# Max over incoming edges in a graph network: one running-max chain per partition against two half chains, and one counting pass against two

## The diff under test

- Each partition's window is split into two halves of 782 edges. Even steps work on the first half, odd steps on the second, so a step's running maximum comes from the step two before, and its semaphore wait is for that one. The ring holds two halves of 23 rows; a group's store writes two pieces for each partition.
- The 46 steps of a round form six groups (8, 8, 8, 8, 8, 6) in place of seven.
- The mask's two instructions and the count stand at separate steps of the chain and are ordered by semaphores in place of drains. The pass that counts the entries equal to the node is gone; whether a node has edges is found once, at the end, by subtracting from each node's edge sum that of the node before, which two small matrix products with shifted identities bring into place.
- The mending of runs that cross a border works on 256 half windows: two gathers and two stores by indirect DMA, four transposes in place of two each time, scans over 256 in place of 128.

```diff
 LASTP = ((0, CUT), (CUT, CW - CUT - (NP - N)))
 HW = CW // 2
 
-NG = 7
-GS = (7, 7, 7, 7, 6, 6, 6)
+NG = 6
+GS = (8, 8, 8, 8, 8, 6)
 GO = tuple(sum(GS[:g]) for g in range(NG + 1))
 STEPS = GO[NG]
 ROUNDS = 34
@@ -51,6 +51,9 @@
 PG = ROUNDS - 2
 LEAD = 21
 Q = WIN // 4
+HALF = WIN // 2
+HSTEPS = STEPS // 2
+W2 = 2 * P
 SLOT0, SLOTW = STEPS, 29
...
-        first_len = fine[:, 500:501]
-        dst0 = fine[:, 501:502]
-        dstz = fine[:, 502:503]
-        dstn = fine[:, 503:504]
+        first_len = fine[:, 500:502]
+        dst0 = fine[:, 502:504]
+        dstz = fine[:, 504:505]
+        dstn = fine[:, 505:506]
...
-                    dve.tensor_copy(dst0, dst_i[:, 0:1])
+                    dve.tensor_copy(dst0[:, 0:1], dst_i[:, 0:1])
+                    dve.tensor_copy(dst0[:, 1:2], dst_i[:, HALF:HALF + 1])
+                    dve.drain()
+                    dve.memset(pen[:, HALF:HALF + 1], 1.0)
                     dve.drain()
                     dve.tensor_scalar(pen[:], pen[:], NEG, None, ALU.mult)
                     dve.drain()
...
-                    dve.tensor_scalar(junk[:], tab[:, :, 0:Q], dst0, None, ALU.is_equal, ALU.add, accum_out=first_len)
+                    for h in range(2):
+                        dve.tensor_scalar(junk[h][:, 0:2, :], tab[:, 2 * h:2 * h + 2, 0:Q], dst0[:, h:h + 1], None,
+                                          ALU.is_equal, ALU.add, accum_out=first_len[:, h:h + 1])
                     dve.drain()
...
+
+        w = sub(places["oh"], ("tailT", KC * W2 * 4), ("scan", KC * W2 * 4), ("fix", 2 * C * 4), ("rowx", 3 * W2 * 4))
+        assert w["rowx"] + 3 * W2 * 4 <= places["part"]
+        tailT = plan.at("tailT", [P, KC, W2], F32, w["tailT"])
+        scan = plan.at("scan", [P, KC, W2], F32, w["scan"])
+        fix = plan.at("fix", [P, 2, C], F32, w["fix"])
+        rowx = plan.at("rowx", [P, 3, W2], F32, w["rowx"])
+        fixi = plan.at("fixi", [P, 2], I32, p2["fixi"])
+        ahead = plan.at("ahead", [P, P], F32, p2["junk"] + 3136)
+        wrap = plan.at("wrap", [P, P], F32, p2["junk"] + 3136 + P * 4)
...
         def run_rows(step, n):
 
-            return runs[N:, :].rearrange("(p w) n -> p (w n)", w=WIN)[:, bass.ds(step * C, n * C)]
+            return runs[N:, :].rearrange("(p h s) n -> p h (s n)", h=2, s=HALF)[:, :, step * C:(step + n) * C]
+
+        def ring_rows(a, n):
+
+            return ring[:].rearrange("p (h a) n -> p h (a n)", h=2)[:, :, a * C:(a + n) * C]
+
+        def edge(i, k):
+
+            return (k % 2) * HALF + HSTEPS * i + k // 2
+
+        def row_of(k):
+
+            return (k % 2) * HSTEPS + k // 2
 
...
@@ -610,8 +635,9 @@
                         for k in range(GO[g], GO[g + 1]):
                             if i and (k - GO[g]) % 4 == 0:
                                 pool.wait_ge(s_ch, STEPS * i + k - LEAD)
-                            pool.indirect_dma_start(ring[:, k, :], None, runs[0:N, :],
-                                                    bass.IndirectOffsetOnAxis(ap=src_i[:, STEPS * i + k:STEPS * i + k + 1], axis=0)
+                            e = edge(i, k)
+                            pool.indirect_dma_start(ring[:, row_of(k), :], None, runs[0:N, :],
+                                                    bass.IndirectOffsetOnAxis(ap=src_i[:, e:e + 1], axis=0)
                                                     ).then_inc(s_g[g], 16)
...
             def _(sp):
                 def store(i, g):
                     wait(sp, s_ch, STEPS * i + GO[g + 1])
-                    sp.dma_start(run_rows(STEPS * i + GO[g], GS[g]),
-                                 ring[:, GO[g]:GO[g + 1], :].rearrange("p s n -> p (s n)")).then_inc(s_st[g], 16)
+                    sp.dma_start(run_rows(HSTEPS * i + GO[g] // 2, GS[g] // 2), ring_rows(GO[g] // 2, GS[g] // 2)).then_inc(s_st[g], 16)
...
+                with nc.allow_non_contiguous_dma(reason="255 single elements, once"):
+                    sp.dma_start(rowi[0:1, 0:W2 - 1], bass.AP(io["dst"].tensor, HALF - 1, [[0, 1], [HALF, W2 - 1]])).then_inc(s_row, 16)
+                    sp.dma_start(rowi[0:1, W2:2 * W2 - 1], bass.AP(io["dst"].tensor, HALF, [[0, 1], [HALF, W2 - 1]])).then_inc(s_row, 16)
...
             @block.vector
             def _(dve):
                 def chain(i, k):
+
+                    n, e, at = STEPS * i + k, edge(i, k), row_of(k)
                     if k in GO:
                         dve.wait_ge(s_g[GO.index(k)], gathered(i, GO.index(k)))
-                    if STEPS * i + k:
-                        dve.wait_ge(s_ch, STEPS * i + k)
-                    before = k - 1 if k else (0 if i == 0 else STEPS - 1)
-                    dve.scalar_tensor_tensor(out=ring[:, k, :], in0=ring[:, before, :],
-                                             scalar=pen[:, STEPS * i + k:STEPS * i + k + 1], in1=ring[:, k, :],
+                    if n >= 2:
+                        dve.wait_ge(s_ch, n - 1)
+                    before = at - 1 if k >= 2 else (at if i == 0 else at + HSTEPS - 1)
+                    dve.scalar_tensor_tensor(out=ring[:, at, :], in0=ring[:, before, :], scalar=pen[:, e:e + 1], in1=ring[:, at, :],
                                              op0=ALU.add, op1=ALU.max).then_inc(s_ch, 1)
 
-                def choose(t):
-                    dve.tensor_scalar(sel[:], iof[:], w_from[:, t:t + 1], None, ALU.is_ge)
-                    dve.drain()
+                def choose_from(t):
+                    if t:
+                        dve.wait_ge(s_count, t)
+                    dve.tensor_scalar(sel[:], iof[:], w_from[:, t:t + 1], None, ALU.is_ge).then_inc(s_from, 1)
+
+                def choose_upto(t):
+                    dve.wait_ge(s_from, t + 1)
                     dve.scalar_tensor_tensor(out=sel[:], in0=iof[:], scalar=w_upto[:, t:t + 1], in1=sel[:],
                                              op0=ALU.is_lt, op1=ALU.mult).then_inc(s_sel, 1)
 
-                def count(t):
+                def count_below(t):
                     dve.wait_ge(s_win, t + 1)
-                    dve.tensor_scalar(junk[:], ps[:, 0:4, 0:Q], nodef[:, t:t + 1], None, ALU.is_le, ALU.add, accum_out=cnt[:, 0, t:t + 1])
-                    dve.drain()
-                    dve.tensor_scalar(junk[:], ps[:, 0:4, 0:Q], nodef[:, t:t + 1], None, ALU.is_equal, ALU.add, accum_out=cnt[:, 1, t:t + 1])
-                    dve.tensor_copy(cnt[:, 2, t:t + 1], ps[:, 3, Q:Q + 1])
+                    dve.tensor_scalar(junk[0][:], ps[:, 0:4, 0:Q], nodef[:, t:t + 1], None, ALU.is_le, ALU.add, accum_out=cnt[:, 0, t:t + 1])
+                    dve.tensor_copy(cnt[:, 2, t:t + 1], ps[:, 3, Q:Q + 1]).then_inc(s_count, 1)
+
+                below, window, before, has, node = (cnt[:, j, :] for j in (0, 2, 3, 4, 5))
+
+                def edge_sums():
+
+                    dve.tensor_scalar(window, window, float(WIN), None, ALU.mult)
+                    dve.tensor_copy(node, nodef[:])
+                    dve.memset(ahead[:], 0.0)
+                    dve.memset(wrap[:], 0.0)
+                    dve.memset(before[:, 0:1], 0.0)
+                    dve.drain()
+                    dve.tensor_tensor(window, window, below, ALU.add)
+                    dve.tensor_copy(ahead[:, 1:P], ident[:, 0:P - 1])
+                    dve.tensor_copy(wrap[:, 0:1], ident[:, P - 1:P])
+                    dve.drain()
+                    dve.tensor_copy(before[:, 1:NT], window[:, 0:NT - 1]).then_inc(s_sums, 1)
 
...
-                            if at == 0 and 0 <= j <= NT:
-                                if j:
-                                    count(j - 1)
-                                if j < NT:
-                                    choose(j)
+                            if 0 <= j < NT:
+                                if at == 0:
+                                    choose_from(j)
+                                if at == 2:
+                                    choose_upto(j)
+                                if at == 18:
+                                    count_below(j)
+                        if i == PG - 1 and g == NG - 1:
+                            edge_sums()
...
-                below, equal, window, end, has, node = (cnt[:, j, :] for j in range(6))
                 for k in range(GO[1]):
                     chain(PG, k)
-                dve.tensor_copy(node, nodef[:])
-                dve.tensor_scalar(has, equal, 0.5, None, ALU.is_ge)
-                dve.tensor_scalar(end, window, float(WIN), float(N - 1), ALU.mult, ALU.add)
-                dve.drain()
-                dve.tensor_tensor(end, end, below, ALU.add)
-                dve.drain()
-                dve.tensor_tensor(end, end, node, ALU.subtract)
-                dve.drain()
-                dve.tensor_tensor(end, end, has, ALU.mult)
-                dve.drain()
-                dve.tensor_tensor(end, end, node, ALU.add)
-                dve.drain()
-                dve.tensor_copy(pos_i[:], end)
+                dve.wait_ge(s_prev, 1)
```

(105 more changed lines are left out.)

## The program it belongs to

```python
N, C, E = (6250, 256, 100000)      # src and dst have 200000 entries, sorted by dst
h = batch_norm(x @ w1.T + b1, g1, bt1)
diff = h[src] - h[dst]
m = jax.ops.segment_max(diff, dst, num_segments=N)
m = jnp.where(jnp.isfinite(m), m, 0.0)
hg = jnp.concatenate([h, m], axis=-1)
hg = jax.nn.gelu(batch_norm(hg @ wg.T + bg, gg, btg))
out = batch_norm(hg @ w2.T + b2, g2, bt2) + res
...
h = jnp.einsum('bfd,edh->bfeh', x, W1) + b1        # 8 experts, three layers, weighted by a softmax
```

## Where the time went without the edit

| what | before |
|---|---|
| time, median of 3 (lowest to highest) | 3225.36 us (3225.36 to 3226.13) |
| the profiled execution: its own time, its span | 3227.99 us, 3226.2 us |
| granted TensorE clock, mean | 0.721 |
| busy over the span: PE, DVE, ACT, POOL | 1460.7, 1711.9, 701.6, 1625.7 us |
| gathers of the rounds on POOL (L613) | x1564, 1540.6 us busy, mean 985 ns |
| steps of the chain on DVE (L694) | x1564, 764.6 us busy, mean 489 ns |

### Profiler output for the unedited kernel

The page is one execution under the profiler, slowest core; times in us unless marked ns, Lnnn a source line. Parts: engine busy times, 40 slices in busy tenths (PEclk is TensorE's granted clock), DMA queues, the critical chain, the costliest instruction groups (busy, mean ns, idle before and its releaser), DMA issues. The chain is left out here.

```text
span 3226.2 us, 22682 instructions
## 1 busy us (share of the span) xinstructions
PE 1460.7 (45%) x7414; PEld 1192.5 (37%) x7414; DVE 1711.9 (53%) x3295; ACT 701.6 (22%) x817; POOL 1625.7 (50%) x1657
## 2 busy tenths in 40 slices
PE   6312322212222111111111110048899999999998
PEld 6301111011111000000000000037799999999998
DVE  6545544545554444454454455358765555655644
ACT  6200000000000000000000000013565565656554
POOL 1577777777777777777777777762100000000000
PEclk9655665656566555555555555569899999999999
DMA  7666666666666666666666666640424243343231
GB/s 221 207 223 213 223 230 221 230 220 217 233 223 223 205 204 206 200 207 201 209 200 206 199 200 215 201 138 28 117 79 133 103 145 122 112 132 110 99 110 70
DMA packets 166265, 567.07 MB, mean 176 GB/s; under 512 B 32742, under 2 KB 69798, under 8 KB 158980
## 3 DMA queue, kind: packets, MB, share of 16 engines
q1 hardware_dynamic: 82740, 346.77, 29.2%
q0 software_dynamic: 83408, 218.87, 23.7%
HBM read 328.58 MB, written 236.93 MB: 175 GB/s over the span
## 5 line engine op out<-in xcount | busy, mean ns | idle before, releaser
L613 POOL DMA_INDIRECT ring<-runs,src_i x1564 | 1540.6, 985 | 555.9 <-issue 401.2
L694 DVE SCALAR_TENSOR_TENSOR ring<-ring,pen 128x256 f32<-128x256 f32 x1564 | 764.6, 489 | 1005.0 <-DMA ring<-runs,src_i 955.8
L813 PE MATMUL ps<-tab,sel 128*128 128x392 f32 x392 | 250.4, 814 | 1509.9 <-DVE sel L701 1509.9
L813 PEld LDWEIGHTS ps<-tab,sel 128*128 128x128 f32 x392 | 118.7, 318 | 1639.8 <-DVE sel L701 1550.3
L1341 ACT ACTIVATE av<-ps,vecs 128x896 f32<-128x896 f32 x224 | 246.3, 1099 | 330.8 <-PE ps L185 330.8
L943 ACT ACTIVATE wbh<-wbr 128x1024 fp32r<-128x1024 f32 x1 | 1.1, 1056 | 1090.8 <-DMA wbr<-in_wgT 1090.8
L1489 DVE TENSOR_TENSOR h2l<-av,h2h 128x896 fp32r<-128x896 f32 x112 | 122.3, 1093 | 203.6 <-ACT h2h L1343 203.6
L1496 DVE SCALAR_TENSOR_TENSOR y<-ps,wv,y 128x256 f32<-128x256 f32 x392 | 168.9, 478 | 109.7 <-PE ps L1689 109.0
L1687 PE MATMUL ps<-fw,h2h 128*128 128x256 f32 x784 | 224.4, 286 | 3.3 <-DVE h2l L1489 3.3
L1688 PE MATMUL ps<-fw,h2l 128*128 128x256 f32 x784 | 221.8, 283 | 0.0
L1689 PE MATMUL ps<-fw,h2h 128*128 128x256 f32 x784 | 221.5, 282 | 0.0
(11 more groups left out here) (256 smaller groups left out, 2659.7 us busy)
## 6 DMA issues: line engine op xcount, KB each, us to landing
runs<-ring SPq DMA_DIRECT2D x136, 896.0 KB, 4.1
fw<-wsp SPq DMA_DIRECT2D x56, 1536.0 KB, 6.5
runs<-ring SPq DMA_DIRECT2D x102, 768.0 KB, 3.9
ring<-runs,src_i POOLq DMA_INDIRECT x1564, 3.0
res_d<-x_all SPq DMA_DIRECT2D x7, 896.0 KB
y<-res_d SPq DMA_DIRECT2D x7, 896.0 KB, 6.8
part<-in_Wx SPq DMA_DIRECT2D x16, 384.0 KB, 5.0
wsp<-part_hi SPq DMA_DIRECT2D x16, 384.0 KB, 4.4
```

Of the source, the lines that this page charges most:

```text
L613: pool.indirect_dma_start(ring[:, k, :], None, runs[0:N, :], bass.IndirectOffsetOnAxis(ap=src_i[:, STEPS * i + k:STEPS * i + k + 1], axis= ...
L694: dve.scalar_tensor_tensor(out=ring[:, k, :], in0=ring[:, before, :], scalar=pen[:, STEPS * i + k:STEPS * i + k + 1], in1=ring[:, k, :], o ...
L813: r = pe.matmul(ps[:, b, 0:Q + 1], sel[:], tab[:, b, :], start=True, stop=True)
```

## Measured

The edit cost 0.74% of the run time.

| what | before | after |
|---|---|---|
| time, median | 3225.53 us | 3247.73 us |
| ratio, 95% interval | | 1.0074 (1.0063 to 1.0085) |
| span of the profiled execution | 3226.2 us | 3248.9 us |
| DVE busy | 1711.9 us | 1495.6 us |
| first to last start of the rounds' gathers | 2015.7 us | 2036.5 us |

A forecast was written before the change was run, and what follows sets the result against it. The prediction took GpSimd's gather instructions to bound the rounds. From 3225.4 us it took 8 us off for fewer groups and added 3 us for mending and set-up, giving 3220 us, rounded, with a range of 3206 to 3229 us.

The forecast's parts named there:

- The step that failed: In the rounds: no POOL wait exceeds 0.3 us, so VectorE's chain and counts and the stores do not hold gathers back.
- a few hundredths of a microsecond on each chain step: In the rounds' chain on VectorE: a possible loss of time per step, taken to lie off the path.
- The stretched gathers in the sum: In the rounds: 1.6 to 2 us surplus per round near the waits; six groups save 0.2 to 0.3 us each, 8 us over 34.
- VectorE's saved work: In the rounds: 49 equality passes of 1.85 us, some 91 us, and the drains go away, all off the path.
- The mending: Behind the rounds: one more indirect gather and store, 1.25 us each, partly hidden, and wider scans and transposes; 2.5 us added.
- the set-up ahead of the rounds: Ahead of the rounds: masks and half lengths set up there add perhaps 0.5 us.
- The way to the other side: Stores and waits stretch gathers, or gathers wait for larger groups: 0.3 us more a round, 3 us mending, 3238 us; slower 0.12.

## Afterwards

### Why the prediction was wrong

The prediction was 3220 us, with a range of 3206 to 3229 us, and within 0.2% as the likeliest outcome; measured were 3247.73 us against 3225.53 us, a ratio of 1.0074 (1.0063 to 1.0085).

**The main cause.** The change runs the running maximum as two half chains, so that a step depends on the one two before it. This lets VectorE start a step every 0.396 us while each lasts 0.479 us; before, a step came every 0.521 us and lasted 0.485 us, with a gap behind it. GpSimd's gather instructions, which bound this stretch, are held back when they start beside such a step: the instruction records show that a held gather waits until the step is over. Before, 591 of 1,564 gathers met a step and 294 were held, by 140 ns on average; after, only 444 met one, but 300 were held, by 218 ns each; 13 gathers that met a step took over 1.35 us, which none did before, with 11.5 us of stretch together. All stretch together went from 43.9 to 70.6 us. A median gather 4 ns shorter gave 6 us back (with only the number of groups changed in the kernel before, it is 4 ns shorter too), so that the rounds took 20.8 us more, which is the bulk of the span's 22.7 us. With the wait for the step just before put back, and everything else of the change kept, the mean gather fell from 998 to 985 ns, the rounds from 2036.5 to 2016.7 us (2015.7 us before), and the time to 3233.81 us: 14 of the 22 us come back. No gather was then held over more than one step of the maximum.

**The step that failed.** The prediction read from the waits (none of POOL's longer than 0.3 us) that VectorE's chain and counts do not hold the gathers back. The row is right, and it still says 0.3 us after the change; the conclusion was wrong. VectorE reached the gathers through their duration and not through a wait, and how closely its steps followed each other mattered, not how long it was busy in all (216 us less). The pace of the chain therefore was on the path, and the prediction put it off the path as "a few hundredths of a microsecond on each chain step"; it was 0.125 us.

**What in a step does it.** SBUF is the memory on the chip that holds the ring of gathered rows; PSUM is the one that TensorE writes. With the first operand of each step read as one repeated PSUM element in place of an SBUF row (which leaves out the running maximum but keeps each step's output and the overlapping pace), the mean stretch of the gathers that met a step fell from 148 to 0 ns, and one execution took 3189.69 us. So it is neither the activity of VectorE nor its signals, but the operand that the step no longer reads from SBUF. The gather itself reads its row numbers from SBUF (`src_i`); that it is this read that is held is likely and not shown. The counting passes, which read PSUM, bear the cause out: no gather that met one was stretched by more than 13 ns, before or after. So does another instruction with two SBUF operands, a subtraction on a piece of the experts' weights, which was left as it is: the 14 gathers that met it in that run were still stretched by 399 ns each. The Trainium skill states this case in "SBUF — State Buffer", section "Who interferes with whom": a VectorE instruction with two SBUF inputs contends with a GpSimd instruction that reads SBUF, since its second input comes through the shared read interface, and one with at most one SBUF input, outside the two-port modes, does not. The 148 and 0 ns agree.

**The stretched gathers in the sum.** The prediction had seen them: a round of 46 gathers took 59.5 us against 57.5 us at the plain rate. It tied them to the waits and the group boundaries, about once or twice for each group, and took 8 us off for having six groups in place of seven. The size was near: by the median gather and gap of 0.957 and 0.305 us the plain rate is 58.1 us for 46, and all stretch comes to 1.3 us for each round. The mechanism was mistaken: with six groups alone in the kernel before, the time was 3225.25 us, 0.9997 of before (0.9988 to 1.0007). The stretch goes with the steps that a gather meets, with six groups as with seven.

**VectorE's saved work.** That the 91 us of counting passes that went away lie off the path was right for the serial chain: without them, but serial, the rounds took 2016.7 us, as before. Where the steps overlap it is not quite so: with the second pass, the drains and the old places of mask and count put back into the changed kernel, it took 3261.03 us, 13 us more, of which its trace has 8.9 us in the rounds, while the passes themselves stretched no gather. Why was not settled.

**The mending.** Behind the rounds, runs of edges that cross a window's border are put right; with half windows this takes a second gather and store. An estimated 2.5 us was added for them, and it took 3.6 us more: 11.0 against 7.4 us from its first gather to the next stage. This term was right in kind and 1.1 us short. It is also the largest known part of the 8 us (3233.81 against 3225.54 us) by which the kernel with the serial chain stays slower than before; the two traces differ by 3.8 us in span, and the rest of the timed difference is not located. The 0.5 us put down for the set-up ahead of the rounds can't be told from the scatter there, 98.1 to 101.9 us over six traces.

**The way to the other side.** The prediction named 3238 us, with 0.12 for slower: stores in two pieces and scattered waits that stretch the gathers, or gathers that wait. It had the right sign and the right place, gathers that last longer, but not the cause. With each step waiting for the one just before, the two-piece stores and the new places of mask and count left the mean gather at 985 ns, and no gap before a gather was longer than 0.3 us.

**What stays open.** What decides whether a waiting gather gets in between two overlapping steps is not shown: of 319 held gathers 14 were held on to a later instruction, the longest for 2.81 us in all. Beside these, holds behind one step of the maximum became longer, 187 against 140 ns on average; by the rule that a hold lasts to the end of the step, those gathers started earlier in it, and why is not known. Whether the memory of the first operand or its being one repeated element freed the gathers was not tried apart.

### What to carry to other kernels

Where an engine never waits but its instructions have a spread in duration, sort them by what the neighbouring engine does at their start: contention hides there, and a view of waits cannot show it. Where GpSimd's gathers bound a stretch, a faster burst on VectorE with two SBUF operands can cost more than it gives. A gap behind each step took 14 us off here. One operand from PSUM took 58 us off, but only with a constant in place of the running maximum; whether a kernel with right values can have that was not tried. That VectorE was busy for 216 us less bought nothing here, while the change of its pace cost 14 us.

### What the runs showed of the hardware

- VectorE steps of 128x256 float32 with two SBUF operands that depend on the step before came every 0.521 us at 0.485 us each; those that depend on the one two before came every 0.396 us at 0.479 us each, so consecutive ones overlap.
- An indirect gather instruction took 0.953 us on GpSimd with VectorE idle or counting from PSUM, 0.953 + 0.148 us on average where it met overlapping steps, and 0.953 us, at most 0.013 us more, where those steps read their first operand as one PSUM element.
- A held gather ended 0.80 to 0.85 us after the end of the VectorE instruction with two SBUF operands that held it: 310 of 312 held gathers in the kernel before, 309 of 319 after the change. Steps that do not overlap held no gather for more than 0.26 us; with overlapping ones 13 gathers were held for 0.4 us or more, up to 1.85 us.
- Even the kernel before loses some 40 us to this: with the stretch of the steps gone, the rounds took 1971.6 us against 2015.7 us.
